# Layer 1 of a four-layer decoder: products side by side in TensorE's array, norm and channel mix in halves, root by square root and reciprocal

## The edit

- Column tiles: logate and d1 are each one bank of eight matmuls whose results, 32 columns wide, go to four column positions of the array; the weights and the left operands of mg and d2 are held twice or four times, so that mg's four products use four row positions, and d2's two halves use two.
- Order: `pk01 d201 pk23 d223 pv01 mg pv23` in place of `pk d2 mg pv`; the first spread, the split of v (`values_low`) and the first products of GpSimd stand earlier.
- Group norm: ScalarE's square root (its table is asked for ahead of it) and then a VectorE reciprocal of 128x512, in place of ScalarE's logarithm and exponential.
- Layer norms: the moments of the last two tiles are taken in layer 1, not at the end of layer 0; the second norm and the channel mix go by halves.
- The clearing of semaphores with its two barriers between layers 1 and 2 is left out.

```diff
-                for k, tiles in enumerate((slice(0, HT + 2), slice(HT + 2, NT))):
-                    pool.wait_ge(next_var, k + 1)
-                    pool.tensor_tensor(next_rstd[:, tiles], next_ve[:, tiles], chip.expo[:, tiles], ALU.pow)
+                pool.wait_ge(next_var, 1)
+                pool.tensor_tensor(next_rstd[:, 0:HT + 2], next_ve[:, 0:HT + 2], chip.expo[:, 0:HT + 2], ALU.pow)
...
-                            if m == 3:
-                                moments_ahead(n, HT + 2, NT)
...
-        BANKS = {'low': (0, 1), 'mw': (4, 5, 6, 7), 'mk': (0, 1, 2, 3), 'logate': (4, 5), 'd1': (6, 7), 'mv': (4, 5, 0, 1), 'mr': (2, 3, 6, 7),
-                 'pk': (4, 5, 0, 1), 'd2': (2, 3, 6, 7), 'mg': (0, 1, 4, 5), 'pv': (6, 7, 2, 3), 'pr': (4, 5, 6, 7), 'pg': (4, 5, 6, 7)}
-        uses = [(what, n, 'dve' if what[0] == 'm' else 'act') for what in BANKS for n in range(len(BANKS[what]))]
+        BANKS = {'low': (0, 1), 'mw': (4, 5, 6, 7), 'mk': (0, 1, 2, 3), 'logate': (4,), 'd1': (6,), 'mv': (4, 5, 0, 1), 'mr': (2, 3, 6, 7),
+                 'pk': (4, 5, 0, 1), 'd2': (2, 3, 6, 7), 'pv': (4, 5, 6, 7), 'mg': (0, 1, 2, 3), 'pr': (4, 5, 6, 7), 'pg': (4, 5, 6, 7)}
+
+        PLAN = ['low', 'mw', 'mk', 'logate', 'd1', 'mv', 'mr', 'pk01', 'd201', 'pk23', 'd223', 'pv01', 'mg', 'pv23', 'pr', 'pg']
+        uses = [(p[:2] if p[2:].isdigit() else p, int(n)) for p in PLAN for n in (p[2:] if p[2:].isdigit() else range(len(BANKS[p])))]
+        uses = [(what, n, 'dve' if what[0] == 'm' else 'act') for what, n in uses]
...
                 mix(xk, 'L1_xattn_ffn_maa_k', h)
+                if h == 0:
+                    ln.normalise(dve, 1)
                 mix(xr, 'L1_xattn_ffn_maa_r', h)
-                if h:
+                if h == 0:
                     for c in range(NC):
                         square(c, 0)
...
         def channel_mix_scalar(act):
+            ln.scalar(act, (0, 1))
             for h in range(2):
                 for c in range(NC):
                     n = 2 * c + h
                     act.wait_ge(k_full, 2 * h + c + 1)
                     act.activation(kk[:, c, half(n)], ps[:, n, :], ACT.Relu).then_inc(relu_ok, 1)
+                if h == 0:
+                    ln.scalar(act, (2, 3))
                 for q in (2 * h, 2 * h + 1):
                     act.wait_ge(r_full, q + 1)
                     act.activation(tanh_r[:, two(q), :], ps[:, 4 + q, :].rearrange("p (j n) -> p j n", j=2), ACT.Tanh, scale=0.5).then_inc(tanh_ok, 1)
 
         def channel_mix_tensor(pe):
+            ln.tensor(pe, (0, 1))
...
-                    if key == ('pr', 0):
-                        spread_values(0, 0)
-                        spread_values(0, 1)
-                    if key == ('pg', 0):
-                        spread_values(1, 0)
-                    if key == ('pg', 2):
-                        spread_values(1, 1)
-                    if what in ('low', 'logate'):
+                    for e, c, ahead in ((0, 0, ('pr', 0)), (0, 1, ('pr', 2)), (1, 0, ('pg', 0)), (1, 1, ('pg', 2)), (2, 0, ('pg', 3))):
+                        if key == ahead:
+                            spread_values(e, c)
+                    if what == 'low':
                         pe.wait_ge(first_ok, NC * n + NC)
-                        src = lambda c: flat(first[:, c, bh(n), :])
-                        if what == 'low':
-                            product(key, m['maa_w1'], slice(0, P), src)
-                        else:
-                            product(key, m['maa_w1'], slice(P, NMIX * KM), src, KM)
+                        product(key, m['maa_w1'], slice(0, P), lambda c: flat(first[:, c, bh(n), :]))
+                    elif what == 'logate':
+
+                        out = begin(key)
+                        for c in range(NC):
+                            for k in range(4):
+                                mm = pe.matmul(out[KM * k:KM * k + KM, :], m['maa_w1'][:, c, P:NMIX * KM], flat(first[:, c, bh(k), :]),
+                                               start=c == 0, stop=c == NC - 1, tile_position=(0, KM * k))
+                        mm.then_inc(full, 1)
+                    elif what == 'mg':
+
+                        pe.wait_ge(low_ok, 4)
+                        out = begin(key)
+                        pe.matmul(out, m['maa_w2e'][KM * n:KM * n + KM, n // 2 * P:(n // 2 + 1) * P], lowB[KM * n:KM * n + KM, :],
+                                  start=True, stop=True, tile_position=(KM * n, 0)).then_inc(full, 1)
                     elif what[0] == 'm':
 
                         i, (c, _h) = MIX[what[1]], ch(n)
-                        pe.wait_ge(low_ok, 4 if i == 4 else 2)
+                        pe.wait_ge(low_ok, 2)
                         out = begin(key)
-                        if i < 4:
-                            lhs, rhs = m['maa_w2'][KM * i:KM * i + KM, c * P:(c + 1) * P], lowA[KM * i:KM * i + KM, half(n)]
-                        else:
-                            lhs, rhs = m['maa_w2e'][:, c * P:(c + 1) * P], lowB[:, half(n)]
-                        tile = (KM * i, 0) if i < 4 else (0, 0)
-                        pe.matmul(out, lhs, rhs, start=True, stop=True, tile_position=tile).then_inc(full, 1)
+                        pe.matmul(out, m['maa_w2'][KM * i:KM * i + KM, c * P:(c + 1) * P], lowA[KM * i:KM * i + KM, half(n)],
+                                  start=True, stop=True, tile_position=(KM * i, 0)).then_inc(full, 1)
                     elif what == 'd1':
-                        if n == 0:
-                            pe.wait_ge(mix_dve, 1)
-                            pe.wait_ge(mix_pool, 1)
-                        product(key, m['decay_w1'], slice(0, KD), lambda c: mixed[:, 0, c, half(n)], KD)
+
+                        pe.wait_ge(mix_dve, 1)
+                        pe.wait_ge(mix_pool, 1)
+                        out = begin(key)
+                        for c in range(NC):
+                            for k in range(4):
+                                mm = pe.matmul(out[KM * k:KM * k + KM, :], m['decay_w1'][:, c, k % 2 * KM:k % 2 * KM + KM], mixed[:, 0, c, half(k // 2)],
+                                               start=c == 0, stop=c == NC - 1, tile_position=(0, KM * k))
+                        mm.then_inc(full, 1)
                     elif what == 'd2':
+                        c, h = ch(n)
                         pe.wait_ge(dec_ok, 2)
                         out = begin(key)
-                        pe.matmul(out, m['decay_w2'][:, (n // 2) * P:(n // 2 + 1) * P], dec[:, half(n)], start=True, stop=True).then_inc(full, 1)
+                        pe.matmul(out, m['decay_w2'][KD * h:KD * h + KD, c * P:(c + 1) * P], dec[KD * h:KD * h + KD, :], start=True, stop=True,
+                                  tile_position=(KD * h, 0)).then_inc(full, 1)
...
+                pe.wait_ge(ruk_ok, NC)
+                pe.wait_ge(act_free, nth(num['pg', 3]))
+                for n in range(4):
+                    pe.matmul(ps[:, 4 + n, :], same[:, :], flat(ruk[:, n // 2, bh(n), :]), start=True, stop=True).then_inc(ru_full, 1)
                 for e in range(2, S1):
-                    spread_values(e, 0)
+                    if e > 2:
+                        spread_values(e, 0)
                     if e == S1 - 1:
                         gather_outputs(e - LATE, range(NC))
                     spread_values(e, 1)
...
-                for h in range(2):
-                    ln1.normalise(dve, h)
+                ln1.normalise(dve, 0)
+                for j in range(HT + 2, NT):
+                    dve.bn_stats(ln1.bn[:, j, :], chip.x[:, j, :]).then_inc(ln1.stats, 1)
+                for j in range(HT + 2, NT):
+                    dve.wait_ge(ln1.stats, j - HT - 1)
+                    dve.bn_aggr(ln1.mv[:, j, :], ln1.bn[:, j, :]).then_inc(ln1.aggr, 1)
+                dve.wait_ge(ln1.aggr, 2)
+                dve.tensor_scalar(ln1.ve[:, HT + 2:NT], ln1.mv[:, HT + 2:NT, 1], EPS0, None, ALU.add).then_inc(ln1.var_ok, 1)
+                dve.wait_ge(ln1.rstd_ok, 1)
+                ln1.normalise(dve, 1)
...
+                        if x == 'g' and n == 2:
+                            values_low(0)
                         scale(i, x, n)
...
-                for c in range(NC):
-                    values_low(c)
...
+                        if (e, c) == (0, 0):
+                            values_low(1)
...
                 def norm(i):
                     n = SEQ[i]
+                    dve.wait_ge(root_ok, i + 1)
+                    dve.reciprocal(sq[:, n // 2, half(n)], sq[:, n // 2, half(n)]).then_inc(rstd_ok, 1)
                     dve.wait_ge(rstd_ok, i + 1)
                     dve.scalar_tensor_tensor(att[:, n // 2, half(n)], ps[:, 4 + n, :], chip.vec('L1_xattn_gn_w', n // 2), sq[:, n // 2, half(n)], ALU.mult, ALU.mult).then_inc(gn_ok, 1)
...
-                    if q % 2:
-                        ln.statistics(dve, q // 2)
-                for h in range(2):
```

(90 more changed lines are left out.)

28 lines of the change are left out of this document (15 added, 13 removed).

## The program it belongs to

```python
# B, E = 4, 256; H = 32 heads of S = 8; the x passed in has 256 rows a batch
xn = _ln(x, ln1_w, ln1_b)
sx = _token_shift(xn, state[:, i1])
xxx = jnp.tanh((xn + sx * maa_x) @ maa_w1).reshape(b, l, 5, 1, EXTRA_MAA)   # EXTRA_MAA = 32
xxx = jnp.matmul(xxx, maa_w2).reshape(b, l, 5, E)
x5 = xn[:, :, None] + sx[:, :, None] * (maa_stack + xxx)
w = jnp.exp(-jnp.exp(time_decay + jnp.tanh(x5[:, :, 1] @ decay_w1) @ decay_w2))  # inner width 64
r, k, v = x5[:, :, 3] @ Wr.T, x5[:, :, 0] @ Wk.T, x5[:, :, 2] @ Wv.T         # then per head
g = jax.nn.silu(x5[:, :, 4] @ Wg.T)
def step(s, rkvw):
    r_t, k_t, v_t, w_t = rkvw
    a = k_t[:, :, :, None] * v_t[:, :, None, :]
    out = jnp.einsum('bhk,bhkd->bhd', r_t, u * a + s)
    return (a + w_t[:, :, :, None] * s, out)
_, outs = jax.lax.scan(step, s0, xs)
a4 = att.reshape(b, l, H, S)
att = ((a4 - m) * jax.lax.rsqrt(var + EPS)).reshape(b, l, E) * gn_w + gn_b   # group norm, per head
x = x + att * g @ Wo.T
xn2 = _ln(x, ln2_w, ln2_b)
sx2 = _token_shift(xn2, state[:, i0])
rr = jax.nn.sigmoid((xn2 + sx2 * ffn_maa_r) @ ffn_Wr.T)                      # channel mix
kk = jnp.square(jax.nn.relu((xn2 + sx2 * ffn_maa_k) @ ffn_Wk.T))
x = x + rr * (kk @ ffn_Wv.T)
```

## Where the time went without the edit

| | before |
|---|---|
| median of 3 runs | 1237.87 us |
| profiled execution | 1236.71 us |
| its span | 1235.0 us |
| PE busy | 1142.1 us (92%) |
| DVE busy | 812.9 us (66%) |
| ACT busy | 649.9 us (53%) |
| POOL busy | 684.2 us (55%) |
| layer 1, from its first to its last instruction | 744.12 to 921.61 us |
| granted clock of TensorE, 780 to 790 us | 0.73 |
| granted clock of TensorE, 890 to 900 us | 0.52 |

### One profiled run, no edit

How to read it: one execution, slowest core, us unless ns; L and a number is a source line. 1 busy time by engine, 2 the same in 40 slices (tenths; PEclk the granted TensorE clock), 3 DMA queues, 4 the chain that set the end, 5 groups by cost and what they waited for, 6 DMA issues and landing times. The chain is left out here.

```text
span 1235.0 us, 20650 instructions
## 1 busy us (share of the span) xinstructions
PE 1142.1 (92%) x7388; PEld 891.0 (72%) x7388; DVE 812.9 (66%) x1984; ACT 649.9 (53%) x1452; POOL 684.2 (55%) x744
## 2 busy tenths in 40 slices
PE   5999999999999999999999997999688999999996
PEld 4788888888888888788878883344456676667674
DVE  6776665686666766666776657579656565666774
ACT  3655654555546555655565322440325655687764
POOL 3656654575646656555676312369105555666874
PEclk9999999999999999999999998899899999999999
DMA  6111210221022102210220200000001100000000
GB/s 216 57 40 42 69 52 18 69 70 51 19 68 69 52 18 69 69 38 32 69 68 19 85 1 17 1 1 0 1 19 43 35 2 2 2 2 1 10 11 18
DMA packets 35111, 47.06 MB, mean 38 GB/s; under 512 B 3865, under 2 KB 22082, under 8 KB 35010
## 3 DMA queue, kind: packets, MB, share of 16 engines
q1 hardware_dynamic: 34640, 44.83, 11.4%
q10 hardware_dynamic: 370, 0.91, 0.2%
HBM read 44.69 MB, written 1.05 MB: 37 GB/s over the span
## 5 line engine op out<-in xcount | busy, mean ns | idle before, releaser
L402 POOL TENSOR_TENSOR a_prob<-a_prob,a_inv_total 128x512 f32<-128x512 f32 x128 | 144.3, 1128 | 208.1 <-DVE a_inv_total L706 208.1
L2020 POOL TENSOR_TENSOR scores<-scores,neg_max 128x512 f32<-128x512 f32 x144 | 147.8, 1045 | 79.4 <-DVE neg_max L1891 79.1
L599 ACT ACTIVATE a_prob<-psum,a_neg_max 128x257 f32<-128x257 f32 x256 | 119.2, 473 | 94.3 <-DVE a_neg_max L703 93.4
L1814 ACT ACTIVATE prob_T<-psum 128x512 f32<-128x512 f32 x192 | 113.1, 600 | 35.6 <-PE psum L1735 34.0
L1735 PE MATMUL psum<-ident,scores 128*128 128x128 f32 x768 | 117.8, 279 | 1.6 <-POOL scores L2020 1.5
L1735 PEld LDWEIGHTS psum<-ident,scores 128*128 128x128 f32 x768 | 85.7, 141 | 36.9 <-issue 16.3
L710 DVE TENSOR_TENSOR a_probT_lo<-psum,a_probT_hi 128x512 fp32r<-128x512 f32 x128 | 88.0, 688 | 32.7 <-ACT a_probT_hi L603 32.2
L1891 DVE CUSTOM_DVE_ANT_0 scores<-psum,ctx_rows 128x256 f32<-128x256 f32 x256 | 93.6, 420 | 18.7 <-PE psum L1735 9.5
L528 PE MATMUL psum<-ident,a_prob 128*128 128x128 f32 x512 | 77.8, 274 | 24.2 <-DVE a_probT_lo L710 21.7
L528 PEld LDWEIGHTS psum<-ident,a_prob 128*128 128x128 f32 x512 | 60.0, 140 | 44.7 <-issue 21.1
L603 ACT ACTIVATE a_probT_hi<-psum 128x512 fp32r<-128x512 f32 x128 | 76.8, 600 | 22.4 <-PE psum L528 22.4
(11 more groups left out here) (352 smaller groups left out, 3342.9 us busy)
## 6 DMA issues: line engine op xcount, KB each, us to landing
wk_raw<-in_L_xattn_wk SPq DMA_DIRECT2D x16, 512.0 KB, 6.4
wq_raw<-in_L_xattn_wq SPq DMA_DIRECT2D x16, 512.0 KB, 5.7
wv_raw<-in_L_xattn_wv SPq DMA_DIRECT2D x16, 512.0 KB, 3.8
wo_raw<-in_L_xattn_wo SPq DMA_DIRECT2D x16, 512.0 KB, 4.0
ctx_rows<-in_ctx SPq DMA_DIRECT2D x3, 512.0 KB, 4.6
x_rows<-in_x SPq DMA_DIRECT2D x2, 512.0 KB, 9.6
ctx_rows<-in_mask_Bx1xSxS_ff SPq DMA_DIRECT2D x1, 1024.0 KB, 5.5
out_dram<-x_rows SPq DMA_DIRECT2D x4, 256.0 KB, 2.1
```

What stands on the lines that cost most here:

```text
L402: pool.tensor_tensor(prob[:, m % 4, :, 0:S], prob[:, m % 4, :, 0:S], rtot[:, m % 4, :].unsqueeze(2).to_broadcast([P, 2, S]), ALU.mult)
L599: act.activation(prob[:, m % 4, q, 0:S + 1], s_bank(g)[:, q, 0:S + 1], ACT.Exp, bias=negm[:, m % 4, q:q + 1], accum_out=tot[:, m % 4, q:q ...
L1814: act.activation(pT[:, i % PT, :], t_bank(i), ACT.Exp, scale=1.0 if on_scalar(i) else -1.0).then_inc(exp_ok, 1)
L2020: pool.tensor_tensor(sc[:, i % SC, :, :], sc[:, i % SC, :, :], m[:, i % SC, :].unsqueeze(2).to_broadcast([P, 2, S]), ALU.subtract).then_in ...
```

## Expected

Layer 1 was taken as bound by TensorE up to the recurrence, VectorE in it and one chain behind it; 13 - 5 + 2 + 1 + 1, some 12 us saved, gave 1226 us, between 1218 and 1234.

## Measured

The kernel needs nearly the same time, 0.26% less.

The changed kernel takes 1233.81 us (median of 20 runs, 1231.79 to 1238.65), the kernel before 1237.3 us in 20 runs beside it; the ratio is 0.9974, with a 95% interval of 0.9965 to 0.9982. That is 3.5 us faster where 11.9 were forecast.

The account below looks back on a forecast made before the run.

Parts of the forecast that it names:

- a case to which the prediction gave 0.13: Whole kernel: its time ends within 0.5% of the kernel before; chance 0.13, against 0.83 for faster and 0.04 for slower.
- half of VectorE's idle time in the recurrence: Recurrence: of 8.6 us VectorE idled before products by k, half counted as saved because GpSimd's bonus product runs ahead.
- the halved second norm and channel mix: Behind Wo: the halved second norm lets the channel mix start about 3 us earlier, of which some 2 last.
- the moved moments: Layer norms: taking the moments out of layer 0 saves under 1 us, counted as 1 in the sum.
- Products and start of the recurrence: Layer 1's start: side-by-side products and v ahead of mg bring VectorE's first product by k near 790, not 799.63.
- d1: Decay's first product behind logate: near 1.8 us instead of 3.62; logate's gain is lost waiting for GpSimd's mix.
- The feared loss: Slower, 1243 us: no column overlap (7 us more), GpSimd's 35 us set the recurrence, only reciprocals stay; slower had chance 0.04.
- The reciprocal: Group norm: about 3.3 us for 512 columns; first half of Wo starts near 883.5, not 878.63; 5 us lost.
- The small terms: Layer 1's edges: moments moved out of layer 0 save under 1 us, the dropped barriers under 1 us.
- the first term: Layer 1 through the recurrence: earlier start and half the idle time before products by k together save about 13 us.
- the sum 13 - 5 + 2 + 1 + 1: Layer 1: start and recurrence 13, group norm -5, channel mix 2, moments 1, barriers 1; some 12 us saved.

## Looking back

### Why the prediction was right in direction and wrong in size

The change was forecast to save 12 us (1226 us, range 1218 to 1234) and saved 3.5 (1233.8 us, the upper edge of the range); that is 0.26%, a case to which the prediction gave 0.13. **The main cause of the small gain is the group norm's root: four VectorE reciprocals of 128x512 at 3.35 us each, three of them ahead of the product with Wo, cost 5.35 us, more than half of the 9.2 us that everything else brought between the end of layer 0 and the start of layer 2.** With logarithm and exponential put back alone, the kernel took 1228.65 us. This cost had been forecast at 5 us, so it explains the small gain and not the miss. The steps of the prediction that failed are two gains: half of VectorE's idle time in the recurrence (4.3 us counted, 0.49 measured) and the halved second norm and channel mix (2 us counted, none measured); 1 us for the moved moments came to nothing as well.

- *Products and start of the recurrence*: VectorE's first product by k, with which the recurrence starts, was put near 790 us in place of 799.63. Measured: 790.67. The place was hit in part by luck: 0.77 of the 8.96 us come from layer 0, and in the traces of four kernels with the same code up to there that product starts anywhere between 791.19 and 794.95. Counted from the end of layer 0, 8.2 us of the 9.6 came. The four mg products take 1.14 us side by side (forecast 0.9, before 5.23), and the clock between 780 and 790 us is granted at 1.00 in place of 0.73, so that the v products take 7.4 us in place of 8.95. With the old order of products and the tiles kept, the stretch from the layer's first instruction to that product took 51.23 us against 49.26 changed and 55.46 before.
- *d1* (the decay's first product, behind logate, the gate's low-rank input): put at 1.8 us, measured 3.34. Logate's shorter time became a 2.19 us pause ahead of d1, which then ran at a lower clock (0.83 from 760 to 770 us in place of 1.00). Both products together, with the pause between them, took 7.46 us in place of 7.74. That logate's gain would be lost was foreseen; that it would take d1's with it was not.
- *The feared loss*: the case for a slower kernel (1243 us) was that the column positions do not overlap and that GpSimd sets the recurrence. Neither holds: logate's eight matmuls took 1.92 us where four had taken 3.62, and VectorE's scans, which wait for GpSimd, idled 0.5 us. Its 1243 us are no full sum either: they are the time before and the 5 us of the reciprocals, and the 7 us of its own condition are not in them unless the other gains cancel them, which it did not say.
- *The reciprocal*: right, and the term best sized. 255 ns for 16 columns and 172 ns for an ordinary operation gave an estimate of 3.3 us for 512 columns; it took 3.35. The cost in place of ScalarE's way was put at 5 us and was 5.35.
- *The recurrence*: here a step failed. The prediction said that half of VectorE's 8.6 us of idle time, "mostly at its start, where GpSimd began late", would go. The stretch shrank by 0.49 us (65.65 to 65.16): the idle time fell only to 6.8 us, and 1.75 us for the split of v's second half, which the sum did not have there, moved into the stretch. The cause was misread: the profile's row for the products by k named ScalarE's write of the first states, which follows TensorE's spread, and the scans, which do wait for GpSimd, idled 0.5 us. Cutting GpSimd's two bonus products to a sixteenth left the recurrence at 65.18 us; cutting TensorE's four bonus products to an eighth brought it to 62.62 us and the kernel to 1230.38. The longest wait at the start (3.00 us before) had come behind the products of r in TensorE's list; it fell to 0.83, but the change also moved the bonus products ahead of half of the third spread, and 2.58 us of waiting arose there. TensorE's list of work is in order, and the spread of the next step stood behind 3.6 us of bonus products. The Trainium skill ("TensorE: Matmul & The Clock Gate", Part 3, "The mechanism") states that matmuls start and end strictly in order; the trace agrees: the spread's input was there at 808.00 us, when a scan ended, and it started at 812.29, behind the bonus products.
- *The halved norm and channel mix*: here the second step failed. They were forecast to start the channel mix 3 us earlier and keep 2 of it. Against the old order put back alone, the start moved 2.6 us, and nothing was kept: from the product with Wo to the last addition the kernel took 43.72 us, 43.42 with the old order put back alone, and 42.98 before. The prediction let 1 of the 3 us go without saying to what, and no term of it stands for the slow clock or for what now lies between the products: the first channel-mix products now come behind a pause of 3.96 us, not 1.89 as in the old order, and take 6.69 us, most of that time at half clock (granted 0.54), in place of 5.26; and 1.04 us of transposes and 0.35 us of waiting stand between the products.
- *The small terms*: the barriers between layers 1 and 2 gave 1.24 us (forecast under 1). The moments moved out of layer 0 save 1.99 us before the layer, and its first low-rank mix starts 1.96 us later within it (14.68 us after its first instruction, 12.72 before): nothing by this reading of the two traces, for which no run was made, not the "under 1" that was counted, and the 13 us of the first term had already counted the earlier start of the layer.

So the sum 13 - 5 + 2 + 1 + 1 measured, in the stretches, 8.7 - 5.35 - 0.74 + 0 + 1.24 = 3.8 us, the 8.7 being 1.99, 6.20 and 0.49. The 0.74 us are less than the spread of that stretch (next paragraph), and only that the 2 us did not come is shown. The missing 8 us are 4.3 in the first term (3.8 of them the recurrence, where 4.3 of its idle time were counted and 0.49 came), 2.7 in the channel mix and 1 in the moments.

What stays open: the stretch from the first product with Wo to the layer's last addition differs by up to 1.2 us (42.66 to 43.84) between five kernels whose code is the same from there on. All of it lies in the products with Wo (9.33 to 10.11 us) and the first ones of the channel mix (6.33 to 6.72 us), which run in part at half clock; why the half clock lasts longer in one than in the other is not known, and differences below 1.2 us there are not attributed to anything. Open too is how much of the 5.35 us is the reciprocal's price and how much VectorE's order: the third reciprocal and norm (4.1 us) stand ahead of the second gate, though the first half of the product with Wo does not need them, and no run moved them. The second half needs all four, so less than 4.1 us may be in it.

### What to carry to other kernels

Price a reciprocal by its columns: by two rows of different width, not by the number of instructions it saves, and set it against the whole chain that it replaces, table loads included. When a row says that idle time ended with one engine, follow that engine's own wait to the queue behind it before naming the slow one; an engine that begins late is no bottleneck as long as nobody's wait ends with it. Time saved ahead of a pause of TensorE is partly paid back in its clock, so a shorter product helps only if the next one can start (here logate's 1.92 us in place of 3.62 left d1 a pause of 2.19 us). And when work is moved ahead in an engine's list, ask whose turn it now delays: here VectorE waited 2.58 us behind the bonus products, which had been moved ahead of half a spread.

### What the runs showed of the hardware

- The reciprocal took 255 ns at 16 columns (read from PSUM) and 3346 ns at 512 (from SBUF), 6.2 ns for each further column. A normalisation of the same 512 columns takes 0.75 us. The Trainium skill ("VectorE: DVE Perf Modes", "First, the fixed hardware budget") says that it is an iterated division in VectorE's pipe; the trace agrees in so far as its 512 columns take 4.5 times as long as those of the normalisation.
- Eight matmuls into four column positions, 32 columns each, took 1.92 us for 16 records, and eight more took 3.34 us behind a pause of 2.19 us; the four matmuls that gave the same results before, not side by side, had taken 3.62 us each time. The granted clock from 760 to 770 us, where both stand, was 0.83, and 0.56 from 763.9 to 767.3 us, where the second eight stand, so they ran mostly at 1.2 GHz and not at 2.4; before, with a pause of 0.50 us, it was 1.00.
